# A 3x3 convolution on TensorE: products of 32 rows by 64 columns inside a strip, 32 by 32 across strips, two tiles to a phase

## The chip, the cores and the metric

The program runs on the 8 cores of one Trainium2 chip, one image of the batch on each. The metric is the device time in microseconds (us) of the slowest core. A core has five engines that run their own instruction streams and wait for one another by semaphores: TensorE (PE, with its weight loads PEld), VectorE (DVE), ScalarE (ACT), GpSimd (POOL) and SyncE (SP), which here only issues transfers (DMAs).

## The reference

Per image, 32 channels of 512x512 in f32:

```python
x = x + L0(_gn(x), ...)      # gate by 2x2 pooling, 1x1 convolution of [product, x], 7x7 attention, sigmoid
x = x + conv3x3(_gn(x), weight, padding 1) + bias     # 32 channels to 32
```

`_gn` subtracts the mean and divides by the standard deviation of each of 16 groups of two channels over the whole image. So the second line can only start when all of the first is there: its statistics need every pixel of y, the sum after the first line.

## The kernel before

The image is cut into 64 tiles of eight rows. A tile is [128, 1024]: partition 32*s + c holds channel c of strip s, and a strip is two rows of 512 pixels that lie side by side in the free dimension; four strips to a tile.

The kernel has three stages.

1. All 64 tiles are loaded once for the statistics of x (L242, and `bn_stats` at L638), from the last tile to the first.
2. Steps 0 to 72 make y: gate, 1x1 convolution (L482, L500), transposes for the channel statistics (L492), 7x7 attention (L523), product and sum (L733, L321). y stays in a ring of 26 tiles in SBUF (`xt`, XRING); the first 38 tiles (STORED) are also written to `y_scratch` (L265).
3. The 3x3 convolution (L553 to L585), from the last tile to the first, as tiles 38 to 63 are still in SBUF when it starts. SP loads the other 38 back, each into the slot of the tile 26 further on, once that one is no longer needed (`load_y`, L274 to L282).

Between stages 2 and 3 a chain of small operations on DVE, PE and ACT makes the parameters: mean and scale of each group, the weights times the scale (`c3_s`, L756, and `c3_f`, L758, the centre tap with the identity of the residual added), the row `mrow` for the image's border (L760) and the output bias.

The convolution has 32 phases. A phase takes one row of each strip (even rows in even phases, odd in odd ones) of a group of four tiles: tile j of the group goes to partitions 32*j to 32*j+31 of PSUM, strip s to bank s of the four banks of this phase (phases take turns with banks 0 to 3 and 4 to 7). Every product is 32 channels in by 32 channels out over 512 pixels (511 for the side taps). Nine taps times four tiles times four strips are 144 products a phase. They come in the order "own" row (L546), "pair" row, the other row of the same strip (L548), and "next", the row in the neighbouring strip (L549 to L551); within each, tile and strip turn, so that consecutive products fall on the 16 blocks of 32 rows by 32 columns of the array. Since a "next" product reads other partitions but adds to the same bank and partitions as products before it, PE waits there until all that went before is done:

```python
if at == 6:
    pe.wait_ge(c3_half, f + 1)
```

One f32 product shows in the trace as two LDWEIGHTS and two MATMUL records.

When a phase is done (`c3_done`), ACT takes two of its banks with the bias to SBUF (L440) and DVE the other two (L777); DVE adds the correction of the first and the last column (L783), and ACT issues four stores of 256 KB, one for each tile of the group (L445). SP's loads of y wait for `c3_done` of whole groups: `group = held // GROUP - (held % GROUP == 0)` and `2 * (GROUPS - group)`, where `held` is the tile in the slot.

Of the kernel before, what the change touches and what calls it, by code (L numbers as in the profile page):

```python
# [20 lines left out]
P = 128  # L21
# [25 lines left out]
GROUP = 4  # L47
GROUPS = TILES // GROUP
PHASES = 2 * GROUPS
# [14 lines left out]

TAPS3 = [(kind, dx) for kind in ("own", "pair", "next") for dx in (1, 0, 2)]
# [20 lines left out]
def build(nc, x, mlp_w, mlp_b, conv_wt, conv_b, att_wt, att_b, c3_wt, c3_b,  # L88
          ident_c, group_c, group_win_c, chscale_c, icentre_c, out):
    with ExitStack() as ctx:  # L90
# [39 lines left out]
        c3_s = sb("c3_s", [P, 3, 3, C])  # L130
        c3_f = sb("c3_f", [P, C])
# [80 lines left out]
        def out_rows(f, j):  # L212

            tile = (GROUPS - 1 - f // 2) * GROUP + j
            return bass.AP(out.tensor, tile * P * N + f % 2 * C * N, [[N, C], [64 * N, 2], [1, N]])
# [24 lines left out]
        def _(sp):  # L240
# [33 lines left out]
            def load_y(k):  # L274
                slot = k % XRING

                sp.wait_ge(y_out[slot], 16 * (k // XRING + 1))

                held = k + XRING
                group = held // GROUP - (held % GROUP == 0)  # L280
                sp.wait_ge(c3_done, 2 * (GROUPS - group))
                sp.dma_start(xt[:, slot, :], y_d[k]).then_inc(y_in[slot], 16)  # L282
# [45 lines left out]
        def _(act):  # L328
# [105 lines left out]
            for f in range(PHASES):  # L434
                slot, banks = f % OTRING, f % 2 * 4

                if f >= OTRING:
                    act.wait_ge(o_out[slot], 64 * (f // OTRING))
                act.wait_ge(c3_done, f + 1)
                act.activation(ot[:, slot, 0:2, :], ps[:, banks:banks + 2, :], ACT.Identity, bias=py[:, 9:10])\  # L440
                    .then_inc(out_act, 1)

                act.wait_ge(out_whole, f + 1)
                for j in range(GROUP):
                    act.dma_start(out_rows(f, j),  # L445
                                  ot[j * C:(j + 1) * C, slot, :, :].rearrange("p (a b) w -> p a (b w)", a=2))\
                        .then_inc(o_out[slot], 16)

            for slot in range(OTRING):
                act.wait_ge(o_out[slot], 64 * len(range(slot, PHASES, OTRING)))  # L450


        @block.tensor
        def _(pe):
# [88 lines left out]
            def input_row(tile, odd, kind, strip):  # L543

                if kind == "own":
                    return tile, odd, strip, 1  # L546
                if kind == "pair":
                    return tile, 1 - odd, strip, 0 if odd else 2  # L548
                if odd:  # L549
                    return (tile, 0, strip + 1, 2) if strip < SUB - 1 else (tile + 1, 0, 0, 2)  # L550
                return (tile, 1, strip - 1, 0) if strip else (tile - 1, 1, SUB - 1, 0)  # L551

            pe.wait_ge(conv_ready, 1)  # L553
            for f in range(PHASES):
                group_at, odd, banks = (GROUPS - 1 - f // 2) * GROUP, f % 2, f % 2 * 4
                if odd == 0:
                    for k in range(group_at - 1, group_at + (GROUP if f == 0 else GROUP - 1)):
                        if 0 <= k < STORED:
                            pe.wait_ge(y_in[k % XRING], 16 * (y_turn(k) + 1))
# [6 lines left out]
                for at, (kind, dx) in enumerate(TAPS3):  # L566
                    if at == 6:

                        pe.wait_ge(c3_half, f + 1)
                    for j in range(GROUP):  # L570
                        for strip in range(SUB):
                            tile, row, quarter, dy = input_row(group_at + j, odd, kind, strip)
                            lanes = slice(quarter * C, quarter * C + C)
                            w = c3_f[lanes, :] if (dy, dx) == (1, 1) else c3_s[lanes, dy, dx, :]
                            rows = mrow[lanes, :] if tile in (-1, TILES) else \
                                xt[lanes, tile % XRING, row * W:(row + 1) * W]
                            to = ps[j * C:(j + 1) * C, banks + strip, :]
                            if dx == 0:
                                rows, to = rows[:, 0:W - 1], to[:, 1:W]
                            elif dx == 2:  # L580
                                rows, to = rows[:, 1:W], to[:, 0:W - 1]
                            last = pe.matmul(to, w, rows, start=(at == 0), stop=(at == 8))  # L582
                    if at == 5:
                        last.then_inc(c3_half, 1)
# [4 lines left out]
        def _(dve):  # L589
# [44 lines left out]
            for i, n in enumerate(reversed(range(TILES))):  # L634
# [5 lines left out]
                if i == TILES // 2:  # L640
# [13 lines left out]
                    for s in range(SUB):  # L654
                        dve.tensor_copy(c3_sum[:, :, s, :], c3_rows[:, :, :]).then_inc(sums_set, 1)

# [97 lines left out]
            dve.wait_ge(sums_set, 2 + SUB)  # L754
            chain(dve.tensor_scalar(py[:, 7:8], py[:, 4:5], py[:, 5:6], None, ALU.mult))
            chain(dve.tensor_scalar(c3_s[:, :, :, :], c3_w[:, :, :, :], py[:, 5:6], None, ALU.mult))  # L756
            dve.sem_inc(agg_ready[1], 1)
            dve.tensor_tensor(c3_f[:, :], c3_s[:, 1, 1, :], centre[:, :], ALU.add).then_inc(conv_ready, 1)  # L758

            dve.tensor_scalar(mrow[:, :], zeros[:, 0:W], py[:, 4:5], None, ALU.add)  # L760
# [10 lines left out]
            for f in range(PHASES):  # L771
                slot, banks = f % OTRING, f % 2 * 4

                if f >= OTRING:
                    dve.wait_ge(o_out[slot], 64 * (f // OTRING))
# [62 lines left out]
```

## Time and profile before

| | |
|---|---|
| runs shown | 973.55 and 971.41 us, median 972.48 us |
| profiled execution | 974.1 us; span of its slowest core 971.9 us, 2.2 us less |
| spans of the 8 cores | 939.5 to 971.9 us; granted clock 0.980 to 0.995 |
| PE busy | 777.1 us (80%) in 10852 matmul records |
| DVE, ACT, POOL busy | 551.4, 311.7, 229.9 us |
| moved by DMA | 203.94 MB, mean 210 GB/s |

The page and all rows are those of core 2, the slowest, unless a group says otherwise. In the table of slices every digit is one fortieth of the span (24.3 us). The convolution runs from 609 us to 964 us, slices 26 to 40.

### The profile page before, as it was taken

The page shows a single profiled execution, that of the slowest core. Times are in us where ns is not written, and L with a number is a line of the kernel's source. Part 1 is how long each engine was busy: PE and PEld are TensorE (multiplying, and loading weights), DVE is VectorE, ACT ScalarE, POOL GpSimd, SP SyncE. Part 2 cuts the span into 40 slices and gives each one's busy share as a digit, 9 for nine tenths or more (in the row PEclk, how much of TensorE's full clock was granted, in tenths as well). Part 3 has the DMA queues.
Part 4 walks back from the last instruction along what each step waited for, and adds up shares of the span by engine and source line. Part 5 has one row for each costly group of instructions (what it writes and reads, how often), then busy time and mean ns, then how long its engine had stood idle before and what let it go on. Part 6 is the DMA issues. An engine that isn't in the chain of part 4 may idle for free.

```text
span 971.9 us, 25118 instructions; the slowest of 8 cores (939.5 to 971.9 us)
## 1 busy us (share of the span) xinstructions
PE 777.1 (80%) x10852; PEld 377.2 (39%) x10852; DVE 551.4 (57%) x815; ACT 311.7 (32%) x423; POOL 229.9 (24%) x132
## 2 busy tenths in 40 slices
PE   0000058999998998999999977999898989999996
PEld 0000024444433443443433422554544554456563
DVE  3569968899998898988998953111111111111111
ACT  0000033566665665655665654000000000001010
POOL 0000012355555454544545453000000000000000
PEclk9999999999999999999999987999999999999998
DMA  7899822689999999999999763246565755644445
GB/s 241 311 308 327 299 87 72 186 249 281 266 284 275 288 276 289 275 271 282 258 285 268 194 185 86 65 136 178 179 204 155 210 157 192 204 125 109 114 100 122
DMA packets 70771, 203.94 MB, mean 210 GB/s; under 512 B 13039, under 2 KB 21487, under 8 KB 70663
## 3 DMA queue, kind: packets, MB, share of 16 engines
q1 hardware_dynamic: 44704, 159.92, 55.8%
q10 hardware_dynamic: 25959, 42.43, 16.3%
q8 instruction: 85, 1.39, 0.6%
q14 instruction: 23, 0.19, 0.1%
HBM read 140.33 MB, written 61.98 MB: 208 GB/s over the span
## 4 chain that ended last, share of the span: by engine, by line
PE 59%; DMA 25%; issue 4%; DVE 4%; SPq 3%; ACT 2%; ACTq 2%; POOLq 0%; POOL 0%; DVEq 0%
PE ps L582 34%; DMA im<-pooled_scratch 12%; DMA xt<-x_dram 7%; PE ps L482 7%; PE ps L500 7%; PE ps L523 7%; DMA pooled_scratch<-statT 5%; PE ps L492 3%; DVE bnx L638 2%; SPq L246 2%; ACTq L373 1%; SPq L258 1%; ACT mixed L390 1%; SPq L259 1%; ACTq L234 1%
## 5 line engine op out<-in xcount | busy, mean ns | idle before, releaser
L582 PE MATMUL ps<-xt,c_s 32*32 32x511 f32 x8180 | 324.1, 607 | 19.3 <-issue 17.3
L582 PEld LDWEIGHTS ps<-xt,c_s 32*32 32x32 f32 x8180 | 166.0, 104 | 153.4 <-issue 78.1
L777 DVE TENSOR_SCALAR mixed<-ps,py 128x1024 f32<-128x1024 f32 x32 | 41.1, 1284 | 308.0 <-PE ps L582 308.0
L321 POOL TENSOR_TENSOR xt<-xt,mixed 128x1024 f32<-128x1024 f32 x64 | 150.5, 2352 | 207.0 <-DVE hmax L704 187.4
L523 PE MATMUL ps<-im,att_s 126*64 126x512 f32 x512 | 131.2, 635 | 27.3 <-DMA im<-pooled_scratch 24.5
L440 ACT ACTIVATE mixed<-ps,py 128x1024 f32<-128x1024 f32 x32 | 35.6, 1114 | 322.8 <-PE ps L582 322.8
L482 PE MATMUL ps<-xt,mix_s 128*128 128x512 f32 x256 | 129.0, 627 | 8.5 <-ACT mixed L390 8.5
L500 PE MATMUL ps<-prod,mix_s 128*128 128x512 f32 x256 | 121.6, 597 | 1.1 <-DVE prod L724 0.9
L309 POOL TENSOR_TENSOR vsum<-xt 128x512 f32<-128x512 f32 x64 | 81.5, 1273 | 164.5 <-DMA xt<-x_dram 118.1
L733 DVE SCALAR_TENSOR_TENSOR mixed<-mixed,ps 128x1024 f32<-128x1024 f32 x64 | 78.2, 1221 | 45.0 <-ACT ps L422 44.4
L390 ACT ACTIVATE mixed<-ps,px 128x1024 f32<-128x1024 f32 x64 | 71.3, 1114 | 99.9 <-PE ps L500 99.9
L638 DVE BATCH_NORM_STATS2 bnx<-xt 128x6 f32<-128x512 f32 x128 | 81.3, 683 | 35.4 <-DMA xt<-x_dram 34.7
L466 PE MATMUL ps<-px,group 128*128 128x1 f32 x2 | 0.6, 348 | 123.7 <-DVEq L603 123.7
L422 ACT ACTIVATE ps<-ps,attb 128x1024 f32<-128x1024 f32 x64 | 69.6, 1088 | 92.9 <-issue 56.6
L724 DVE SCALAR_TENSOR_TENSOR prod<-xt,px,ps 128x1024 f32<-128x1024 f32 x64 | 81.5, 1273 | 6.9 <-ACT ps L400 6.9
L482 PEld LDWEIGHTS ps<-xt,mix_s 128*128 128x128 f32 x256 | 44.1, 192 | 90.6 <-issue 90.6
L715 DVE TENSOR_REDUCE stat<-ps 128x32 f32<-128x1024 f32 x64 | 77.9, 1218 | 0.0
L716 DVE TENSOR_REDUCE stat<-ps 128x32 f32<-128x1024 f32 x64 | 77.7, 1215 | 0.0
L427 ACT ACTIVATE mixed<-xt,px 128x1024 f32<-128x1024 f32 x64 | 72.9, 1139 | 4.2 <-POOL xt L321 4.2
L492 PEld LDWEIGHTS ps<-ident,mixed 128*128 128x128 f32 x512 | 59.4, 141 | 35.2 <-issue 34.1
L523 PEld LDWEIGHTS ps<-im,att_s 126*64 126x64 f32 x512 | 32.2, 140 | 103.5 <-issue 56.8
L492 PE MATMUL ps<-ident,mixed 128*128 128x128 f32 x512 | 66.5, 273 | 0.1
(84 smaller groups left out, 408.8 us busy)
## 6 DMA issues: line engine op xcount, KB each, us to landing
im<-pooled_scratch SPq DMA_DIRECT2D x128, 451.5 KB
xt<-x_dram SPq DMA_DIRECT2D x102, 512.0 KB, 17.9
out_dram<-mixed ACTq DMA_DIRECT2D x128, 256.0 KB, 4.5
y_scratch<-xt SPq DMA_DIRECT2D x38, 512.0 KB, 16.2
xt<-y_scratch SPq DMA_DIRECT2D x38, 512.0 KB, 6.7
im<-pooled_scratch SPq DMA_DIRECT2D x128, 56.4 KB
pooled_scratch<-zeros ACTq DMA_DIRECT2D x16, 260.0 KB
pooled_scratch<-statT ACTq DMA_DIRECT2D x128, 32.0 KB, 7.1
```

The source lines that it names most:

```text
L309: pool.tensor_tensor(vsum[:, n % 2, :], xt[:, slot, 0:W], xt[:, slot, W:N], ALU.add)\
L321: pool.tensor_tensor(xt[:, slot, :], xt[:, slot, :], mixed[:, n % MRING, :], ALU.add)\
L390: act.activation(mixed[:, n % MRING, :], ps_mix.rearrange("p a n -> p (a n)"), ACT.Identity, bias=px[:, 9:10]).then_inc(mixed_done, 1)
L482: pe.matmul(ps_mix[:, r, :], mix_s[:, 1, :], xt[:, slot, r * W:(r + 1) * W], start=True, stop=False)
L492: last = pe.transpose(ps_tr[:, b // CH, b % CH * P:b % CH * P + P], mixed[:, n % MRING, b * P:(b + 1) * P], ident[:, :])
L500: last = pe.matmul(ps_mix[:, r, :], mix_s[:, 0, :], prod[:, n % 2, r * W:(r + 1) * W], start=False, stop=True)
L523: last = pe.matmul(att_banks(n)[64 * h:64 * h + 64, r, :], att_s[0:TAPS, :], im[0:TAPS, slot, h, r * SROW:r * SROW + W], start=True, stop= ...
L582: last = pe.matmul(to, w, rows, start=(at == 0), stop=(at == 8))
L638: last = dve.bn_stats(bnx[:, n, r, :], xt[:, slot, r * W:(r + 1) * W])
L715: dve.tensor_reduce(dst[:, 0], src, AX_X, ALU.max)
L724: dve.scalar_tensor_tensor(out=prod[:, new % 2, :].rearrange("p (r w) -> p r w", r=2), in0=xt[:, new % XRING, :].rearrange("p (r w) -> p r ...
L733: dve.scalar_tensor_tensor(out=mixed[:, n % MRING, :], in0=mixed[:, n % MRING, :], scalar=1.0, in1=att_banks(n).rearrange("p a n -> p (a n ...
```

## The change

- A phase is now one pair of tiles (h = 0 and 1) with both rows of each strip. PSUM partitions 64*h + 32*r + c hold channel c of output row r of tile h; the bank is still the strip, and `PHASES` is still 32.
- Inside a strip, one input row contributes to both output rows. The two weights stand side by side in `c3_in_s` ([128, 2, 3, 2, 32]), so a product is 32 channels in by 64 columns out: 2 rows, 3 taps, 4 strips and 2 tiles are 48 products.
- Across strips, row 1 of a strip goes to row 0 of the strip below, and row 0 to row 1 of the strip above, with `c3_next`: 3 taps, 4 strips, 2 tiles and 2 directions are 48 products of 32 by 32. They stand behind the wait for `c3_half`.
- ACT stores each tile's 64 partitions with one transfer of 512 KB, and before the second of a phase it waits for `c3_half` of the next phase.
- SP's load of y into the slot of an odd tile waits for `c3_done` of the phase of that tile's pair; into that of an even tile, for `c3_half` of the phase two further on.
- The weights are laid out in stage 1 at tile 32 of 64 (`c3_in`, `c3_one`, on DVE) and scaled before the convolution in one operation over 384 elements (`c3_in_s`), then two over 96 (`c3_next`). PE starts after the first of them; the second half of phase 0 waits for all.

```diff
@@ -44,9 +44,7 @@
 MRING = 10
 IMRING = 3
 OTRING = 4
-GROUP = 4
-GROUPS = TILES // GROUP
-PHASES = 2 * GROUPS
+PHASES = TILES // 2
 STORED = TILES - XRING
 LAG_TR = 1
 LAG_STAT = 2
...
-TAPS3 = [(kind, dx) for kind in ("own", "pair", "next") for dx in (1, 0, 2)]
...
@@ -127,8 +121,11 @@
         att_w = sb("att_w", [P, 64])
         att_s = sb("att_s", [P, 64])
         c3_w = sb("c3_w", [P, 3, 3, C])
-        c3_s = sb("c3_s", [P, 3, 3, C])
-        c3_f = sb("c3_f", [P, C])
+
+        c3_in = sb("c3_in", [P, 2, 3, 2, C])
+        c3_in_s = sb("c3_in_s", [P, 2, 3, 2, C])
+        c3_one = sb("c3_one", [P, 2, 3, 2, C])
+        c3_next = sb("c3_next", [P, 2, 3, C])
         c3_rows = sb("c3_rows", [C, 3, C])
         c3_sum = sb("c3_sum", [C, 3, SUB, C])
         edges = sb("edges", [P, 2])
@@ -209,10 +206,10 @@
         sums_set = sem("sums_set")
 
 
-        def out_rows(f, j):
-
-            tile = (GROUPS - 1 - f // 2) * GROUP + j
-            return bass.AP(out.tensor, tile * P * N + f % 2 * C * N, [[N, C], [64 * N, 2], [1, N]])
+        def out_rows(f, h):
+
+            tile = (PHASES - 1 - f) * 2 + h
+            return bass.AP(out.tensor, tile * P * N, [[N, 2 * C], [64 * N, 2], [1, N]])
 
         def pooled_rows(k, copy):
 
@@ -277,8 +274,10 @@
                 sp.wait_ge(y_out[slot], 16 * (k // XRING + 1))
 
                 held = k + XRING
-                group = held // GROUP - (held % GROUP == 0)
-                sp.wait_ge(c3_done, 2 * (GROUPS - group))
+                if held % 2:
+                    sp.wait_ge(c3_done, PHASES - held // 2)
+                else:
+                    sp.wait_ge(c3_half, min(PHASES + 2 - held // 2, PHASES))
                 sp.dma_start(xt[:, slot, :], y_d[k]).then_inc(y_in[slot], 16)
 
             for step in range(TILES + 2):
@@ -435,19 +434,22 @@
                 slot, banks = f % OTRING, f % 2 * 4
 
                 if f >= OTRING:
-                    act.wait_ge(o_out[slot], 64 * (f // OTRING))
+                    act.wait_ge(o_out[slot], 32 * (f // OTRING))
                 act.wait_ge(c3_done, f + 1)
                 act.activation(ot[:, slot, 0:2, :], ps[:, banks:banks + 2, :], ACT.Identity, bias=py[:, 9:10])\
                     .then_inc(out_act, 1)
 
                 act.wait_ge(out_whole, f + 1)
-                for j in range(GROUP):
-                    act.dma_start(out_rows(f, j),
-                                  ot[j * C:(j + 1) * C, slot, :, :].rearrange("p (a b) w -> p a (b w)", a=2))\
+                for h in range(2):
+
+                    if h and f + 1 < PHASES:
+                        act.wait_ge(c3_half, f + 2)
+                    act.dma_start(out_rows(f, h),
+                                  ot[64 * h:64 * h + 64, slot, :, :].rearrange("p (a b) w -> p a (b w)", a=2))\
                         .then_inc(o_out[slot], 16)
 
             for slot in range(OTRING):
-                act.wait_ge(o_out[slot], 64 * len(range(slot, PHASES, OTRING)))
+                act.wait_ge(o_out[slot], 32 * len(range(slot, PHASES, OTRING)))
 
 
         @block.tensor
@@ -540,48 +542,57 @@
                                  py[0:C, 7:8], start=True, stop=True)
             last.then_inc(par_mm[1], 1)
 
-            def input_row(tile, odd, kind, strip):
-
-                if kind == "own":
-                    return tile, odd, strip, 1
-                if kind == "pair":
-                    return tile, 1 - odd, strip, 0 if odd else 2
-                if odd:
-                    return (tile, 0, strip + 1, 2) if strip < SUB - 1 else (tile + 1, 0, 0, 2)
-                return (tile, 1, strip - 1, 0) if strip else (tile - 1, 1, SUB - 1, 0)
+            def y_row(tile, row, lanes):
+                if tile in (-1, TILES):
+                    return mrow[lanes, :]
+                return xt[lanes, tile % XRING, row * W:(row + 1) * W]
+
+            def columns(dx):
+
+                return (slice(1, W), slice(0, W), slice(0, W - 1))[dx], (slice(0, W - 1), slice(0, W), slice(1, W))[dx]
 
             pe.wait_ge(conv_ready, 1)
             for f in range(PHASES):
-                group_at, odd, banks = (GROUPS - 1 - f // 2) * GROUP, f % 2, f % 2 * 4
-                if odd == 0:
-                    for k in range(group_at - 1, group_at + (GROUP if f == 0 else GROUP - 1)):
-                        if 0 <= k < STORED:
-                            pe.wait_ge(y_in[k % XRING], 16 * (y_turn(k) + 1))
+                first, banks = (PHASES - 1 - f) * 2, f % 2 * 4
+                for k in range(first - 1, first + (3 if f == 0 else 2)):
+                    if 0 <= k < STORED:
+                        pe.wait_ge(y_in[k % XRING], 16 * (y_turn(k) + 1))
 
                 if f == 1:
                     pe.wait_ge(y_ready, 1)
                 if f >= 2:
                     pe.wait_ge(out_act, f - 1)
                     pe.wait_ge(out_dve, f - 1)
-                for at, (kind, dx) in enumerate(TAPS3):
-                    if at == 6:
-
-                        pe.wait_ge(c3_half, f + 1)
-                    for j in range(GROUP):
+
+                for row in range(2):
+                    for dx in (1, 0, 2):
+                        to, at = columns(dx)
                         for strip in range(SUB):
-                            tile, row, quarter, dy = input_row(group_at + j, odd, kind, strip)
-                            lanes = slice(quarter * C, quarter * C + C)
-                            w = c3_f[lanes, :] if (dy, dx) == (1, 1) else c3_s[lanes, dy, dx, :]
-                            rows = mrow[lanes, :] if tile in (-1, TILES) else \
-                                xt[lanes, tile % XRING, row * W:(row + 1) * W]
-                            to = ps[j * C:(j + 1) * C, banks + strip, :]
-                            if dx == 0:
-                                rows, to = rows[:, 0:W - 1], to[:, 1:W]
-                            elif dx == 2:
-                                rows, to = rows[:, 1:W], to[:, 0:W - 1]
-                            last = pe.matmul(to, w, rows, start=(at == 0), stop=(at == 8))
-                    if at == 5:
-                        last.then_inc(c3_half, 1)
+                            lanes = slice(strip * C, strip * C + C)
+                            for h in range(2):
+                                last = pe.matmul(ps[64 * h:64 * h + 64, banks + strip, to],
+                                                 c3_in_s[lanes, row, dx, :, :].rearrange("p a c -> p (a c)"),
+                                                 y_row(first + h, row, lanes)[:, at],
+                                                 start=(row == 0 and dx == 1), stop=False)
+                last.then_inc(c3_half, 1)
+
+
+                pe.wait_ge(c3_half, f + 1)
+                if f == 0:
+                    pe.wait_ge(conv_ready, 4)
+                for dx in (1, 0, 2):
+                    to, at = columns(dx)
+                    for strip in range(SUB):
+                        lanes = slice(strip * C, strip * C + C)
+                        for h in range(2):
+
+                            below, above = (strip + 1) % SUB, (strip - 1) % SUB
+                            tile = first + h - (strip == SUB - 1)
+                            pe.matmul(ps[64 * h:64 * h + C, banks + below, to], c3_next[lanes, 1, dx, :],
+                                      y_row(tile, 1, lanes)[:, at], start=False, stop=(dx == 2))
+                            tile = first + h + (strip == 0)
+                            last = pe.matmul(ps[64 * h + C:64 * h + 64, banks + above, to], c3_next[lanes, 0, dx, :],
+                                             y_row(tile, 0, lanes)[:, at], start=False, stop=(dx == 2))
                 last.then_inc(c3_done, 1)
 
 
@@ -653,6 +664,14 @@
                     dve.wait_ge(sums_set, 2)
                     for s in range(SUB):
                         dve.tensor_copy(c3_sum[:, :, s, :], c3_rows[:, :, :]).then_inc(sums_set, 1)
+                    for row in range(2):
+                        for to in range(2):
+                            dve.tensor_copy(c3_in[:, row, :, to, :], c3_w[:, 1 + row - to, :, :]).then_inc(sums_set, 1)
+
+                    dve.memset(c3_one[:, :, :, :, :].rearrange("p a b c o -> p (a b c o)"), 0.0).then_inc(sums_set, 1)
+                    dve.wait_ge(sums_set, 2 + SUB + 5)
+                    for row in range(2):
+                        dve.tensor_copy(c3_one[:, row, 1, row, :], centre[:, :]).then_inc(sums_set, 1)
 
             chain = Chain(0)
 
@@ -751,13 +770,20 @@
                                            op0=ALU.mult, op1=ALU.subtract))
             spread(1, chain, py, ps_pary)
             scale(1, chain, py, ps_pary, 0)
-            dve.wait_ge(sums_set, 2 + SUB)
+            dve.wait_ge(sums_set, 2 + SUB + 7)
             chain(dve.tensor_scalar(py[:, 7:8], py[:, 4:5], py[:, 5:6], None, ALU.mult))
-            chain(dve.tensor_scalar(c3_s[:, :, :, :], c3_w[:, :, :, :], py[:, 5:6], None, ALU.mult))
+            def flat(part):
+                return part[:, :, :, :, :].rearrange("p a b c o -> p (a b c o)")
+
             dve.sem_inc(agg_ready[1], 1)
-            dve.tensor_tensor(c3_f[:, :], c3_s[:, 1, 1, :], centre[:, :], ALU.add).then_inc(conv_ready, 1)
-
-            dve.tensor_scalar(mrow[:, :], zeros[:, 0:W], py[:, 4:5], None, ALU.add)
+            dve.scalar_tensor_tensor(out=flat(c3_in_s), in0=flat(c3_in), scalar=py[:, 5:6], in1=flat(c3_one),
+                                     op0=ALU.mult, op1=ALU.add).then_inc(conv_ready, 1)
+            dve.tensor_scalar(c3_next[:, 0, :, :], c3_w[:, 2, :, :], py[:, 5:6], None, ALU.mult)\
+                .then_inc(conv_ready, 1)
+            dve.tensor_scalar(c3_next[:, 1, :, :], c3_w[:, 0, :, :], py[:, 5:6], None, ALU.mult)\
+                .then_inc(conv_ready, 1)
+
+            dve.tensor_scalar(mrow[:, :], zeros[:, 0:W], py[:, 4:5], None, ALU.add).then_inc(conv_ready, 1)
 
             dve.wait_ge(par_mm[1], 3)
 
@@ -772,7 +798,7 @@
                 slot, banks = f % OTRING, f % 2 * 4
 
                 if f >= OTRING:
-                    dve.wait_ge(o_out[slot], 64 * (f // OTRING))
+                    dve.wait_ge(o_out[slot], 32 * (f // OTRING))
                 dve.wait_ge(c3_done, f + 1)
                 dve.tensor_scalar(ot[:, slot, 2:4, :], ps[:, banks + 2:banks + 4, :], py[:, 9:10], None, ALU.add)\
                     .then_inc(out_dve, 1)
```

## Rows read from the trace of the kernel before

**Rows 1.** The page, the chain that ended last, by line.
```profile
PE ps L582 34%; DMA im<-pooled_scratch 12%; DMA xt<-x_dram 7%; PE ps L482 7%; PE ps L500 7%; PE ps L523 7%; DMA pooled_scratch<-statT 5%; PE ps L492 3%; DVE bnx L638 2%; SPq L246 2%; ACTq L373 1%; SPq L258 1%; ACT mixed L390 1%; SPq L259 1%
```

**Rows 2.** Windows 609:861 and 861:962, core 2: length, busy per engine (records), clock, DMA share, GB/s.
```profile
609.00:861.00 252.00, 232.46 (x6242) 126.76 (x6241) 30.99 (x45) 23.39 (x21) 0.00 (x0) 0.97 0.56 169
861.00:962.00 101.00, 100.36 (x2946) 58.82 (x2945) 14.58 (x20) 11.14 (x10) 0.00 (x0) 1.00 0.47 110
```

**Rows 3.** The page, costliest groups, of the phases: busy us, mean ns | idle before.
```profile
L582 PE MATMUL ps<-xt,c_s 32*32 32x511 f32 x8180 | 324.1, 607 | 19.3 <-issue 17.3
...
L777 DVE TENSOR_SCALAR mixed<-ps,py 128x1024 f32<-128x1024 f32 x32 | 41.1, 1284 | 308.0 <-PE ps L582 308.0
```

**Rows 4.** Timeline of PE's weight loads in one phase: start, length, ..., xrecords [idle before].
```profile
871.34 0.24 PEld L582 LDWEIGHTS ps<-xt,c_s 32*32 32x32 f32 x32 [0.96 <-PE ps L582]
...
872.23 0.55 PEld L582 LDWEIGHTS ps<-xt,c_s 32*32 32x32 f32 x32 [0.32 <-issue]
873.08 0.75 PEld L582 LDWEIGHTS ps<-xt,c_s 32*32 32x32 f32 x31 [0.30 <-issue]
...
874.13 0.77 PEld L582 LDWEIGHTS ps<-xt,c_f 32*32 32x32 f32 x31 [0.25 <-issue]
874.80 5.37 PEld L582 LDWEIGHTS ps<-xt,c_s 32*32 32x32 f32 x160
881.14 0.15 PEld L582 LDWEIGHTS ps<-xt,c_s 32*32 32x32 f32 x12 [0.97 <-PE ps L582]
```

**Rows 5.** Timeline of PE in one step of stage 2.
```profile
222.66 1.94 PE L523 MATMUL ps<-im,att_s 126*64 126x512 f32 x8
224.52 1.98 PE L482 MATMUL ps<-xt,mix_s 128*128 128x512 f32 x4
...
227.22 1.88 PE L500 MATMUL ps<-prod,mix_s 128*128 128x512 f32 x4
```

**Rows 6.** The chain in order of time, pieces in the convolution: start, length.
```profile
635.22 1.94 issue
...
683.01 2.63 issue
...
730.93 3.37 issue
...
778.60 2.51 issue
```

**Rows 7.** DMA view, 609 to 861 us; the last line is of 861 to 962.
```profile
q8 instruction: 48, 0.79, 1.3%
...
out_dram<-mixed ACTq DMA_DIRECT2D x84, 256.0 KB, 5.8
xt<-y_scratch SPq DMA_DIRECT2D x38, 512.0 KB, 6.7
...
q8 instruction: 23, 0.38, 1.4%
```

**Rows 8.** Timeline of a burst of loads and of stores, issues of SP and ACT.
```profile
653.36 2.98 SPq L282 DMA_DIRECT2D xt<-y_scratch  x4
...
654.85 1.54 ACTq L445 DMA_DIRECT2D out_dram<-mixed  x2
```

**Rows 9.** Groups of instructions in stage 1.
```profile
L638 DVE BATCH_NORM_STATS2 bnx<-xt 128x6 f32<-128x512 f32 x128 | 81.3, 683 | 35.4 <-DMA xt<-x_dram 34.7
...
L655 DVE COPY c_sum<-c_rows 32x96 f32<-32x96 f32 x4 | 0.7, 234 | 0.0
```

**Rows 10.** Timeline between stage 2 and the convolution.
```profile
607.87 0.37 DVE L756 TENSOR_SCALAR c_s<-c_w,py 128x288 f32<-128x288 f32 x1
...
608.36 0.82 PE L539 MATMUL ps<-py,c_sum 32*128 32x1 f32 x6 [0.45 <-DVEq L757]
```

**Rows 11.** Timeline at the end.
```profile
965.43 2.77 ACTq L445 DMA_DIRECT2D out_dram<-mixed  x4
```

**Rows 12.** Core 1: its records of L582, kind, min/median/max ns, first and last start.
```profile
L582 PE MATMUL ps<-xt,c_f x1024: 584/587/612, 610.4 to 951.2; 32*32 32x512 f32 x171
```

## The prediction

> **What bounds the kernel now.** I read the page's chain first [rows 1]: the largest share, 34% of the span, is the products of the convolution (L582), and no other engine's work stands between them. The stretches [rows 2] show two speeds. From 861 to 962 us PE is busy 100.36 of 101 us; from 609 to 861 us it has gaps, and the clock averages 0.97. ACT and DVE take 1.28 us for their halves of a phase and then wait for PE, DVE 308 us in all [rows 3]. So the stage is PE's own, and the question is what PE waits for inside it.
>
> The first answer is the timeline of weight loads in one phase [rows 4]. It lasts from 871.34 to 881.14 us, 9.80 us for 144 products, that is nine rounds of 16 products (32 loads each). The rounds start at 871.34, 872.23, 873.08 and 874.13: 0.89, 0.85, then 1.05 us, and the five after them, 160 loads in 5.37 us, keep 1.07. The two matmul records of a product need 0.43 us each: in the 1x1 convolution four records take 1.88 us [rows 5], of which the last is 0.59 long (587 ns [rows 12]), so (1.88 - 0.59) / 3 = 0.43. A round can thus take 0.86 us, and does so only right behind the wait for `c3_half`. The loads tell why: the first round's 32 start within 0.24 us, the second's within 0.55, the third's within 0.75. I read it so: a round is 64 records of PE, and what PE can hold ahead is about that; a block's next load comes into reach only when the record of the same block a round before has ended, 0.59 us after its start and not 0.43, and the load is then no longer hidden. The Trainium skill, "TensorE: Matmul & The Clock Gate", in its table of specifications, gives a queue of 64 with weight loads pulled ahead of running matmuls; by that rule, the trace agrees, a round of 16 products fills it exactly.
>
> The second answer is in the chain's order of time [rows 6]: four "issue" pieces of 1.94 to 3.37 us in which PE waits for nothing in the kernel. 6242 records are 21.7 phases of 288, which at 9.80 would be 212 us; they took 252, so 40 us are lost before 861 us and none after. The queue "q8 instruction" [rows 7] brings 23 packets while PE runs 5891 records, 256 a packet: PE's own instructions. At 9.80 us a phase of 576 records, a packet lasts 4.4 us. The loads of y and their 6.7 us landings fall in the same stretch and end with it, four of 512 KB in one burst beside the stores [rows 7, 8]. So the packets come late behind the burst.
>
> **The change, part by part.** *Products inside a strip.* 96 products of 32 by 32 become 48 of 32 by 64, on eight blocks, each six times. A round is now 8 products, 32 records, so two rounds fit into what PE holds. No row shows a 32 by 64 product. The nearest are L523's, 64 columns on both column halves at once: eight records in 1.94 us, (1.94 - 0.59) / 3 = 0.45 a pair, its first load included [rows 5], with the loads hidden. The other bound is today's 1.05 a round. I take 0.86, since both the width and the count of records lie nearest to L523. Six rounds are 5.16 us; the last record starts 0.43 before their end and some 0.12 later for the stagger (half of the 0.24 of sixteen blocks), and behind it stands the wait, 0.59 for the record and 0.06 to the next load: 5.50 us.
>
> *Products across strips.* 48 of 32 by 32 on sixteen blocks, three rounds behind the wait, as today: 871.34 to 874.13, 2.79 us [rows 4]. New is that the next products have another shape. The nearest row is the passage from L523 to L482 [rows 5]: L523's last record starts at 224.01, L482's first at 224.52, and its four records take 0.10 longer than L500's, so 0.61 us in place of 0.43, and no block starts before the last has ended. I add 0.61: 3.40 us. The bound below is nothing, the blocks running on as today. A phase is 5.50 + 3.40 = 8.90 us against 9.80, and 32 of them 285 us.
>
> *Instructions.* A phase has 384 records, so a packet lasts 256 / 384 x 8.90 = 5.9 us in place of 4.4, and 48 packets are needed in place of 72. A packet may come 1.5 us later before PE stops. The diff's waits don't make the loads single: the even tile's slot waits for `c3_half` of two phases on, and the odd one behind it in SP's queue waits for a `c3_done` already passed, so they go in pairs, 1 MB, together with ACT's second store of 0.5 MB. That is 1.5 MB at a time in place of 3. Of the four pieces in [rows 6] the 1.5 us alone leave 0.4 to 1.9 us, 4.5 in all, and the smaller burst works the same way. I take 4 us for all stalls; bounds 0 and 40 x 48 / 72 = 27.
>
> *The queues.* ACT's new wait holds back the second store and the next eviction: `c3_half` comes 5.5 us after `c3_done`, the next eviction is due after 8.9, and PE asks for it a phase later. Covered; without the cover some 3 us. A load is issued about twelve phases before PE needs it, 100 us against 6.7 us to land. The stores at the end are two of 512 KB in place of four of 256, whose issue took 2.77 us [rows 11]: 0, bounds -1 and +2.
>
> *Stage 1.* DVE gets four copies like those of L655 (0.23 us each), a memset and two more copies, under 2 us, while it idles 34.7 us for loads of x [rows 9]. 0; 2 us if that cover were gone.
>
> *Before the convolution.* The three small products (L539) no longer wait for c_s, 0.37 us [rows 10]; the new operation has 384 elements in place of 288, some 0.5, and ends before they do, 0.82. -0.3 us. `c3_next` and `mrow` lie beside the first 4.9 us of phase 0.
>
> **The sum.** Today 353 us hold 9188 of the 9216 records, so the stage takes 354. New: 285 + 4 = 289, 65 less and 0.3. Core 2's execution of 974.1 becomes 908.8. Core 1 starts the stage later, at 610.4 us [rows 12]; 610.4 - 0.3 + 289, with core 2's 8.0 us behind the last product and the 2.2 around the span, is 909.3, and sets the time. The execution shown is 1.6 us above the median of the runs: **908 us**, 6.6% faster.
>
> **The rivals.**
> 1. *The passage between shapes is free.* For it: no row shows 32 by 32 to 32 by 64. Against: [rows 5]. 0.61 less a phase, 20 us: 888. Chance 0.07.
> 2. *Instruction packets stay late* (the pairing above: the loads are not single). For it: loads, store and the rest still meet at the half. Against: a packet lasts a third longer. 27 us in place of 4: 931. Chance 0.12.
> 3. *Loads of 64 columns don't hide.* Both parts keep 1.05 a round: 6 x 0.19 more and some 0.4 for the larger stagger, a phase of 10.44, 49 us more: 957, no change that can be told. For it: blocks share the load path, and today's rounds stretch. Against: L523. Chance 0.06.
> 4. *Slower: two row groups can't write one bank at once.* Now strip s reads row group s for bank s ("own", "pair") or one other, so a bank has one writer. In the new second part bank s takes the strip above on the even column blocks and the strip below on the odd ones. If they take turns, three rounds become six: 3 x 1.07 more a phase, 103 us: 1011, 4% slower. It decides from 2.6 us a phase ((992 - 908) / 32). Against: the column blocks end on different partitions. Chance 0.05.
>
> On the fourth, the Trainium skill, "TensorEngine Tiling (Array Packing)", Gotcha 1: PSUM Pressure, has that different row tiles can't use one PSUM bank at the same time; no run here shows whether that holds for different partitions of a bank.
>
> **How the numbers follow.** The forecast has 0.70, from 893 (no stall, half the passage) to 925 (rounds of 0.93). With rivals 1 and 2 the time is faster in 0.89 of the cases; rival 3 is within 2% (953 to 992, about what a measurement tells from no change), 0.06; rival 4 slower, 0.05. The range leaves out the last two and the ends of the others: 887 to 937.
>
> **What would show it.** Right: phases of 8.9 us late in the stage; weight loads in rounds of 0.86 in the first part; about 0.6 us between the last product across strips and the next load; q8 with about 48 packets in the stage; "issue" in the chain near 4 us and the convolution 289 us long. A round of 1.05 in the first part is rival 3, a second part over 5 us rival 4, "issue" pieces at every pair of loads rival 2. It would be wrong altogether if the clock granted in the stage fell from the 1.00 of [rows 2] with the denser array, or if a y load came too late.

## The result, and the profile after

The changed kernel takes **909.16 us** (median of 11 runs), against 977.5 us (median of 10, the two shown first among them) for the kernel before. Comparing like with like, the ratio is **0.930, 95% interval 0.926 to 0.934**: 7% faster. The forecast was 908 us and 6.6%. Both kernels have a second, slower state in some of their runs; those are left out of the ratio.

The profiled execution took 912.17 us, its span is 910.3 us on core 4. The page after; the answer to [rows 1] is its last line, and the stage's 34% are now 19 + 8 + 4:

```profile
span 910.3 us, 18920 instructions; the slowest of 8 cores (897.3 to 910.3 us)
...
PE 726.8 (80%) x7780; PEld 302.5 (33%) x7780; DVE 552.9 (61%) x823; ACT 312.5 (34%) x423; POOL 229.9 (25%) x132
...
PE ps L573 19%; DMA im<-pooled_scratch 13%; DMA xt<-x_dram 9%; PE ps L591 8%; PE ps L484 7%; PE ps L525 6%; PE ps L502 6%; DMA pooled_scratch<-statT 6%; PE ps L594 4%; PE ps L494 3%; SPq L243 2%; ACTq L231 1%; ACTq L372 1%; SPq L255 1%; ACT mixed L389 1%
```

The stretches, to be held against [rows 2]. The columns are length, busy time of PE, PEld, DVE, ACT and POOL with their records, clock, DMA share and GB/s:

```profile
616.00:850.00 234.00, 230.40 (x5026) 90.39 (x5033) 38.96 (x59) 28.95 (x26) 0.00 (x0) 1.00 0.72 200
850.00:900.00 50.00, 49.23 (x1097) 19.32 (x1082) 7.29 (x10) 5.57 (x5) 0.00 (x0) 1.00 0.58 121
```

The two speeds are gone. PE is busy 98% of both stretches, and the clock, 0.97 while y was loaded before, is 1.00 throughout. The stops of [rows 6], behind which it fell, are gone too: the longest stop left on this core is 0.35 us.

The timeline of PE's loads in one phase, the answer to [rows 4]; L573 is the products inside a strip, L591 and L594 those across:

```profile
883.70 0.23 PEld L573 LDWEIGHTS ps<-xt,c_in_s 32*64 32x64 f32 x16 [0.84 <-issue]
883.70 5.40 PE L573 MATMUL ps<-xt,c_in_s 32*64 32x512 f32 x96
...
884.18 0.18 PEld L573 LDWEIGHTS ps<-xt,c_in_s 32*64 32x64 f32 x8 [0.25 <-issue]
884.61 0.18 PEld L573 LDWEIGHTS ps<-xt,c_in_s 32*64 32x64 f32 x8 [0.25 <-issue]
885.04 0.18 PEld L573 LDWEIGHTS ps<-xt,c_in_s 32*64 32x64 f32 x8 [0.25 <-issue]
...
888.04 0.18 PEld L573 LDWEIGHTS ps<-xt,c_in_s 32*64 32x64 f32 x8 [0.25 <-issue]
889.23 0.10 PEld L591 LDWEIGHTS ps<-xt,c_next 32*32 32x32 f32 x1 [1.01 <-PE ps L573]
```

Eight loads start every 0.43 us, one batch for each batch of eight matmul records, none late, none stretched. Two such batches make a round of 0.86 us. From 883.70 to 889.23 is the first part, 5.53 us. The chain in order of time gives the whole phase:

```profile
874.91 5.41 PE ps L573 x96
883.77 5.41 PE ps L573 x96
892.63 5.41 PE ps L573 x96
```

8.86 us from one to the next, of which the second part has 8.86 - 5.53 = 3.33. On core 4, 29 of the 31 steps from one phase to the next are just that long.

### The profile page after: what moved, and what is told of

Same layout as the page of the kernel before. It is cut to its first block, busy times and chain, and to the rows that moved or that the text cites. A ratio compares the mean times of both kernels' runs of the same rounds, so it can differ in the third digit from the quotient of the medians.

```text
span 910.3 us, 18920 instructions; the slowest of 8 cores (897.3 to 910.3 us)
## 1 busy us (share of the span) xinstructions
PE 726.8 (80%) x7780; PEld 302.5 (33%) x7780; DVE 552.9 (61%) x823; ACT 312.5 (34%) x423; POOL 229.9 (25%) x132
## 4 chain that ended last, share of the span: by engine, by line
PE 54%; DMA 28%; DVE 4%; issue 4%; SPq 4%; ACT 3%; ACTq 2%; POOL 1%; POOLq 0%; DVEq 0%
PE ps L573 19%; DMA im<-pooled_scratch 13%; DMA xt<-x_dram 9%; PE ps L591 8%; PE ps L484 7%; PE ps L525 6%; PE ps L502 6%; DMA pooled_scratch<-statT 6%; PE ps L594 4%; PE ps L494 3%; SPq L243 2%; ACTq L231 1%; ACTq L372 1%; SPq L255 1%; ACT mixed L389 1%
## 5 line engine op out<-in xcount | busy, mean ns | idle before, releaser
L573 PE MATMUL ps<-xt,c_in_s 32*64 32x511 f32 (+1 forms) x3072 | 173.9, 592 | 0.3 <-issue 0.3
L525 PE MATMUL ps<-im,att_s 126*64 126x512 f32 x512 | 133.5, 646 | 33.7 <-DMA im<-pooled_scratch 31.4
L591 PE MATMUL ps<-xt,c_next 32*32 32x512 f32 (+1 forms) x1530 | 108.8, 597 | 4.0
L594 PE MATMUL ps<-xt,c_next 32*32 32x512 f32 (+1 forms) x1530 | 109.1, 598 | 0.0
L573 PEld LDWEIGHTS ps<-xt,c_in_s 32*64 32x64 f32 x3072 | 65.0, 132 | 107.0 <-issue 107.0
```

Of the source, the lines that this page charges most:

```text
L525: last = pe.matmul(att_banks(n)[64 * h:64 * h + 64, r, :], att_s[0:TAPS, :], im[0:TAPS, slot, h, r * SROW:r * SROW + W], start=True, stop= ...
L573: last = pe.matmul(ps[64 * h:64 * h + 64, banks + strip, to], c3_in_s[lanes, row, dx, :, :].rearrange("p a c -> p (a c)"), y_row(first + h ...
L591: pe.matmul(ps[64 * h:64 * h + C, banks + below, to], c3_next[lanes, 1, dx, :], y_row(tile, 1, lanes)[:, at], start=False, stop=(dx == 2))
L594: last = pe.matmul(ps[64 * h + C:64 * h + 64, banks + above, to], c3_next[lanes, 0, dx, :], y_row(tile, 0, lanes)[:, at], start=False, sto ...
```

## The experiments

All times of "the stage" below run from the first start of one of its products to the last start of one, on the slowest core of the profiled execution: 354.1 us before, 284.8 after. The time lost to stalls is that less 32 times the undisturbed phase (9.80, 8.86): 40.5 us before (30 to 41 over the eight cores), 1.3 after (at most 3.0 on any core).

### What ended the stalls: fewer records, or smaller bursts

**The changed kernel with the transfers of before.**

```diff
-                if held % 2:
-                    sp.wait_ge(c3_done, PHASES - held // 2)
-                else:
-                    sp.wait_ge(c3_half, min(PHASES + 2 - held // 2, PHASES))
+                quad = held // 4 - (held % 4 == 0)
+                sp.wait_ge(c3_done, 2 * (TILES // 4 - quad))
...
-                for h in range(2):
-                    if h and f + 1 < PHASES:
-                        act.wait_ge(c3_half, f + 2)
-                    act.dma_start(out_rows(f, h), ...)
+                for j in range(4):
+                    act.dma_start(out_quarter(f, j), ...)     # 32 partitions, 256 KB
```

> The changed kernel with the transfers of before: y loads four at a time behind c3_done of two phases, and four stores of 256 KB right behind the eviction. Theory 1 (the lost 40 us went because a phase has a third fewer PE records, so that an instruction packet may come later): phases stay 8.86 us, the stalls rise from 1 to 3 us to at most 8, ratio to before at most 0.94. Theory 2 (they went because the bursts are smaller): stalls of about 27 us, ratio about 0.957.

Measured: ratio 0.9355 (0.932 to 0.939). The products' starts, by kind (min/median/max ns, first and last start):

```profile
L573 PE MATMUL ps<-xt,c_in_s x3072: 584/587/639, 616.9 to 902.1; 32*64 32x511 f32 x124, 32*64 32x512 f32 x68
...
L594 PE MATMUL ps<-xt,c_next x1530: 587/588/612, 622.4 to 905.6; 32*32 32x511 f32 x128, 32*32 32x512 f32 x64
```

The stage is 905.6 - 616.9 = 288.7 us, 5 lost (1 to 8 over the cores). The ratio of the change itself is 0.930. With a third fewer records the old bursts do little harm.

**The kernel before with finer transfers.**

```diff
-                sp.wait_ge(c3_done, 2 * (GROUPS - group))
+                phase, turn = 2 * (GROUPS - group), (-held) % GROUP
+                if turn % 2:
+                    sp.wait_ge(c3_half, min(phase + 1 + turn // 2, PHASES))
+                else:
+                    sp.wait_ge(c3_done, min(phase + turn // 2, PHASES))
...
                 for j in range(GROUP):
+                    if j == 2 and f + 1 < PHASES:
+                        act.wait_ge(c3_half, f + 2)
```

> The kernel before with its products, but y loads one at a time, each half a phase after the last, and two of its four stores held until half of the next phase. Theory 1 (number of records): a packet still lasts 4.4 us, so half or more of the 40 us stay, ratio 0.975 to 0.995. Theory 2 (size of the bursts): stalls under 8 us, ratio about 0.965.

Measured: ratio 0.983 (0.980 to 0.987), 1.7% faster than before.

```profile
L588 PE MATMUL ps<-xt,c_s x8180: 583/587/613, 618.5 to 957.2; 32*32 32x511 f32 x154, 32*32 32x512 f32 x46
L588 PE MATMUL ps<-xt,c_f x1024: 584/587/612, 617.7 to 948.5; 32*32 32x512 f32 x171
```

957.2 - 617.7 = 339.5 us, 26 lost on this core (17 to 26 over all), in place of 30 to 41. Theory 1 stands, theory 2 has a share: with the old products, loads that really come one at a time, with half of the stores held back, take away some 15 us, and over half of the loss stays.

### What made the rounds 0.86 us

**32x64 products split in two.**

```diff
-                            for h in range(2):
-                                last = pe.matmul(ps[64 * h:64 * h + 64, banks + strip, to],
-                                                 c3_in_s[lanes, row, dx, :, :].rearrange("p a c -> p (a c)"),
+                            for part in range(4):
+                                h, r = part // 2, part % 2
+                                last = pe.matmul(ps[32 * part:32 * part + 32, banks + strip, to],
+                                                 c3_in_s[lanes, row, dx, r, :],
```

> The changed kernel, each 32x64 product as two of 32x32 (rows 0 and 1 apart): phases, banks, transfers as in the change, records per phase as before. If the width, and with it the number of records in a round, made the rounds 0.86 us: rounds of 1.05 to 1.07 in the first part again, a phase of 9.7 to 9.9 us, the convolution 310 to 317 us without stalls, ratio 0.955 to 0.975. If the order of phases or the fewer patterns of reading made it: a phase of 8.9 us or less, ratio 0.93.

Measured: ratio **1.009** (1.005 to 1.012), so nothing of the gain is left, and the kernel is 0.9% slower than before. Late in the stage an undisturbed phase is 9.80 us. Its first part, in the timeline of loads:

```profile
919.53 6.29 PEld L574 LDWEIGHTS ps<-xt,c_in_s 32*32 32x32 f32 x192
...
926.79 0.10 PEld L592 LDWEIGHTS ps<-xt,c_next 32*32 32x32 f32 x1 [0.96 <-PE ps L574]
```

7.26 us where the 32x64 form has 5.53: 192 loads in 6.29 us are six rounds of 1.05. So the layout of the phase, its banks and its reading of both rows earn nothing; the width does, and with it the number of records in a round: the two changed together. The expectation of the total missed, though. It gave the stage 310 to 317 us without stalls and a ratio of at most 0.975; the stage took 364, and 51 us were lost to stalls on the slowest core (38 to 51). The stops of PE with nothing in the kernel to wait for are only 23.7 us of it (us in total, times, longest):

```profile
PE ps L574 <- issue: 23.7, 22, 2.2
```

The transfers here are the change's own. They help a kernel with 576 records a phase not at all: 51 us lost, against 40 with bursts of four and 26 with single loads. SP's timeline in the changed kernel shows that the loads are not single:

```profile
639.39 0.80 SPq L281 DMA_DIRECT2D xt<-y_scratch  x2
```

Loads go in pairs, at each `c3_half`, the moment at which ACT is let go to issue its second store.

The stores have a part of their own. The last load of y is issued at 852.2 us in the kernel of split products; behind it only outputs are stored, two transfers of 512 KB a phase. The stretch below is to be held against the second of [rows 2], where four of 256 KB were stored a phase:

```profile
865.00:964.00 99.00, 93.26 (x2668) 51.05 (x2643) 13.11 (x18) 10.03 (x9) 0.00 (x0) 1.00 0.49 102
```

2668 records are 9.3 phases, 91 us at 9.80, so 8 us were lost in 99 with no load running (7 to 9 on every core); the kernel before lost 1 in 101. With this many records the stores of the change make PE's stops worse, not better. They are larger, and the second is held back to the half. The kernel with finer transfers also holds stores back, but of 256 KB, and lost 2 to 4 us in its last 104, so the size is the likelier part. No run changed it alone here.

**Side taps over half the columns, in the kernel before and in the changed one.**

```diff
                             if dx == 0:
-                                rows, to = rows[:, 0:W - 1], to[:, 1:W]
+                                rows, to = rows[:, 0:HW2 - 1], to[:, 1:HW2]
                             elif dx == 2:
-                                rows, to = rows[:, 1:W], to[:, 0:W - 1]
+                                rows, to = rows[:, 1:HW2], to[:, 0:HW2 - 1]
```

(The changed kernel has the same cut in `columns`.)

> The kernel before, with the side taps (dx 0 and 2) over 255 columns in place of 511; the centre taps stay whole, so the output lacks the side taps' part in the right half. Records per round are the same 64. If a round of 16 blocks is long because a block's next load waits for the end of the same block's record a round before (a record ends 0.16 us after its columns): a short round is 0.21 + 0.21 + 0.19, about 0.62 us, a phase about 7.1 us. If PE can't start more than 32 loads in 1.05 us whatever the length: all rounds stay 1.05, a phase 9.8 us.

> The changed kernel with the same cut of the side taps to 255 columns. By the first theory the short rounds of eight 32x64 blocks take 0.43 us: the first part is 3.6 us in place of 5.33, a phase about 6.3. If loads came at 32 in 1.05 us at most, a short round of 16 loads would take 0.53 us and the first part 4.0.

Both kernels leave out the side taps' part in the right half of the image. Each ran once: 963.63 us for the first, 896.28 for the second. The whole phases missed both expectations: 7.1 and 6.3 us were expected, and the stage divided by 32 is 10.7 and 8.3 us. Stops of PE lie between, for a reason below; the rounds can be read where no packet is late. The kernel before with short side taps, loads in phase 0 (its first two rounds, whole and short, begin at 611.13 and 612.02):

```profile
611.13 0.23 PEld L582 LDWEIGHTS ps<-xt,c_f 32*32 32x32 f32 x32
...
612.02 3.50 PEld L582 LDWEIGHTS ps<-xt,c_s 32*32 32x32 f32 x159 [0.32 <-issue]
616.06 0.24 PEld L582 LDWEIGHTS ps<-xt,c_s 32*32 32x32 f32 x32 [0.54 <-PE ps L582]
```

The part takes 616.06 - 611.13 = 4.93 us, and within 0.02 us the same on all eight cores. With whole side taps it takes 6.63: in the trace of before its first load starts at 609.11, that behind the wait at 615.74. That is 1.70 less over four short rounds, 0.43 each, 1.05 to 0.62 as the first theory has it. And 159 loads in 3.50 us are 45 a us, where 32 in 1.05 were to be the most. So PE has no such limit on starting loads.

The changed kernel with short side taps, the chain late in the stage:

```profile
839.72 3.71 PE ps L574 x96
846.01 1.86 PE ps L574 x37
848.26 2.44 PE ps L574 x51
854.64 3.71 PE ps L574 x96
```

Undisturbed, 96 records end in 3.71 us in place of 5.41: again 1.70 over four rounds, 0.86 to 0.43. Sixteen loads in 0.43 us is faster than 0.53, the rival's bound. What the phases lost is in the pieces between: here no y is loaded any more, yet two phases take 14.92 us and not 12.6. The instruction queue over 845 to 885 us of this kernel, and two of the six stops of PE that the chain has there:

```profile
q8 instruction: 8, 0.13, 1.2%
...
852.87 1.06 issue
...
867.64 1.22 issue
```

Eight packets came in 40 us, one in 5.0 us, with the stores of outputs alone beside them, and PE stopped six times for 0.4 to 1.2 us. I read it as instructions coming too late again, at 5.0 us a packet where they were in time at 5.9.

### What a phase still spends beyond its rounds

In the changed kernel a phase has nine rounds, 7.7 us, and takes 8.86. Two gaps make most of the difference: the wait for `c3_half`, and the passage back to 32x64.

**Two phases interleaved.**

```diff
-            for f in range(PHASES):
+            for f in range(0, PHASES, 2):
+                inside(f)          # 32x64, increments c3_half
+                inside(f + 1)
+                across(f)          # waits for c3_half >= f + 1, 32x32, increments c3_done
+                across(f + 1)
...
-                if held % 2: ...
+                sp.wait_ge(c3_done, min(PHASES + 1 - (held + 1) // 2, PHASES))
```

> The changed kernel with two phases interleaved: inside(f), inside(f+1), across(f), across(f+1), so that the shape of products changes once a phase and not twice, and the wait for c3_half is long satisfied where it stands. In the trace of the changed kernel the wait costs 0.72 us from the last record's start to the next record's, the change of shape 0.51. If these two are what a phase spends beyond its rounds: two phases take 16.9 us in place of 17.7, 13 us less in all, ratio to before 0.917. If the rounds of 1.05 us that come when across(f+1) follows across(f) without a wait take it back: 17.5 us or more, ratio 0.927 to 0.93.

Measured: ratio 0.9215 (0.918 to 0.925), between the two forecasts. The chain shows the phases where the first theory put them:

```profile
860.39 10.47 PE ps L570 x192
...
877.36 10.47 PE ps L570 x192
```

16.97 us for two phases in place of 17.72. The gain is given back in part at the end. In the changed kernel the last product starts at 900.9 and the span ends at 910.3, 9.4 us later. Here:

```profile
L592 PE MATMUL ps<-xt,c_next x1530: 583/588/613, 629.1 to 893.8; 32*32 32x511 f32 x127, 32*32 32x512 f32 x65
...
core 4: 905.0 us, clock 0.983
```

11.2 us. The last two phases end 3.2 us apart, and ACT, which issues the stores of the first, isn't free for its half of the second:

```profile
892.80 3.11 ACTq L444 DMA_DIRECT2D out_dram<-mixed  x2
896.01 1.11 ACT L436 ACTIVATE mixed<-ps,py 128x1024 f32<-128x1024 f32 x1 [3.63 <-issue]
```

Its copy starts 2.26 us behind the last product's start; in the changed kernel it is 0.68 (2.07 to 2.34 against 0.68 to 0.69 over the cores). These 1.6 us are nearly all of the 1.8; little is left for stores that meet, which the expectation of the next run names as the cause.

**The last two phases as in the change.** The loop above stops at PHASES - 2, and the last two run inside, across, inside, across. The changed kernel ran beside it.

> The interleaved kernel with its last two phases as in the change (inside, across, inside, across), so that the stores of the last two phases don't meet at the end. In the interleaved kernel the core ends 11.0 us after the last product's start, in the changed one 9.4. If the end is the stores: 1.6 us less behind, 0.8 more in the phases, about 1 us less than the interleaved one and 9 to 11 less than the changed one. If not: no gain over the interleaved kernel.

> The changed kernel itself, for the comparison with the interleaved ones on the same chip: ratio 0.926 to 0.934.

Measured: 898.85 us, ratio **0.920** (0.916 to 0.924), against 908.95 us and 0.930 (0.927 to 0.934) for the changed kernel on the same chip: 10 us faster, the intervals apart.

```profile
L592 PE MATMUL ps<-xt,c_next x1530: 586/587/614, 620.9 to 884.1; 32*32 32x511 f32 x127, 32*32 32x512 f32 x65
...
core 4: 893.5 us, clock 0.993
```

The end is back to 9.4 us. This version beats both kernels. Against the plain interleaved one the ratios, 0.920 and 0.9215, are within each other's intervals; only the traces tell the two apart.

## Why the prediction was right, and where its steps were off

| step | forecast | measured |
|---|---|---|
| a round of 32x64 products | 0.86 us | 0.86 us |
| first part, to the first load across | 5.50 us | 5.53 us |
| second part, with the passage | 3.40 us | 3.33 us |
| phase | 8.90 us | 8.86 us |
| stalls | 4 us | 1.3 us (at most 3.0) |
| start of the convolution | -0.3 us | -0.4 us |
| behind the last product's start | as before (8.7 us, or 8.0 behind its end) | 9.4 us |
| the stage | 289 us | 285 us |
| start of the stage on the slowest core | 610.1 us | 616.1 us |

**The rounds.** The reason given, that PE holds about 64 records and one round of sixteen blocks is 64, fits every run. With whole taps rounds are 0.86 us wherever they have 32 records; with 64 they take 1.05, but for the first two behind a wait (0.89 and 0.85 in [rows 4]). With half the columns a round shrinks by what the reason says, which a limit on the rate of loads doesn't allow. It remains a reading: no run varied the number of records held, and none set 32 records in a round apart from products of 64 columns. Rival 3 is out.

**The passage and the wait.** 0.61 us were taken from L523 and L482: 0.51 from the last record's start to the next, and 0.10 for slower records behind it. The last record across starts at 883.19 and the next load at 883.70, again 0.51 later; behind it only 0.05 are lost, as the second batch of loads follows after 0.48 in place of 0.43. Rival 1, a free passage, is out. So is rival 4: the second part, 3.33 us with the passage, has no room for six rounds. Two row groups do write one bank at once, on different partitions, at no cost that the trace shows. The Trainium skill, "TensorEngine Tiling (Array Packing)", Gotcha 1: PSUM Pressure, has that different row tiles can't do so; where their partitions of the bank differ, the measured 3.33 us decide against it.

**The stalls.** The number was in its bounds, the reasoning behind it half right; that the 4 us came close to the 1.3 is in part luck. That a packet may come later (5.9 us of work each, not 4.4) does nearly all: with the transfers of before the changed kernel still loses only 5 us, and the kernel before with single loads still 26 on its slowest core. The step "the smaller burst works the same way" failed. The pairs with a store at the half did nothing for 576 records a phase (51 us lost). With 384 they leave 1.3 in place of 5.

The sum of 4 us also counted too little. It took 1.5 us off each of the four pieces of [rows 6], which are 10.5 of the 40 us. The chain has twelve more pieces of "issue" between 0.11 and 1.29 us in the same stretch, 7.7 us together, and the other 22 us are no stops: phases around them ran longer than 9.80. One cause of that went unsaid, the clock. Behind each of the four stops of [rows 6] it was granted at the lower of its two levels, 1.2 GHz in place of 2.4:

```profile
639.00:641.00 2.00, 2.00 (x58) 0.85 (x33) 0.00 (x0) 0.00 (x0) 0.00 (x0) 0.50 0.03 10
687.00:689.00 2.00, 2.00 (x37) 0.69 (x41) 0.00 (x0) 0.00 (x0) 0.00 (x0) 0.50 0.73 291
735.00:737.00 2.00, 1.91 (x27) 0.29 (x32) 0.00 (x0) 0.00 (x0) 0.00 (x0) 0.50 0.25 94
782.00:784.00 2.00, 1.93 (x39) 0.46 (x33) 0.00 (x0) 0.00 (x0) 0.00 (x0) 0.50 0.38 145
```

What it cost shows in a phase with such a stretch and no stop, set beside one late in the stage:

```profile
638.30 11.27 PE ps L582 x272
...
871.34 9.76 PE ps L582 x268
```

That is 1.5 us, four times some 6 us (an estimate). So the clock is the smaller part of the loss: core 3, where it stayed at 1.00 through the stage, lost 30 us all the same. Nor did every long stop bring it down: on core 5 it stayed at 1.00 behind one of 3.05 us. Why the other phases ran longer stays open. After the change the clock never fell inside the stage.

**The small ones.** The parameters: from the start of L755's operation, 607.62, to the first product, 609.11, were 1.49 us; after, 615.04 to 616.12, 1.08. The new operation lasts 0.62 us and not 0.5, and is still covered:

```profile
615.04 0.21 DVE L774 TENSOR_SCALAR py<-py 128x1 f32<-128x1 f32 x1
615.36 0.74 PEld L541 LDWEIGHTS ps<-py,c_sum 32*128 32x128 f32 x6 [0.87 <-DVEq L778]
...
615.41 0.62 DVE L779 SCALAR_TENSOR_TENSOR c_in_s<-c_in,py,c_one 128x384 f32<-128x384 f32 x1 [0.16 <-DVE py L774]
```

The end was costed at nothing and took 0.7 us more. With four stores of 256 KB in the changed kernel it is 914.6 - 905.6 = 9.0 us, so some 0.4 of the 0.7 is the size of the stores; the eight cores agree within 0.1 us in each kernel, in one execution each.

**What the total owes to chance.** The stage came out 4 us shorter than forecast, and on the slowest core it began 6 us later than taken over from the trace of before. Over the cores the stage began at 587 to 610 us before and 604 to 617 us after, but at 597 to 607 in the second profile of the same changed kernel. That is the spread between executions of stages 1 and 2, which the change hardly touches; one profile of each can't separate the two microseconds that DVE got in stage 1. The profiled execution was forecast at 909.3 us and took 912.17. The agreement of 908 with 909 is closer than the steps deserve; the phase, within 0.04 us, is what the rows really fixed.

## What to carry to other kernels

Where small products turn over the blocks of the array, count the records between two uses of the same block: here a round of 64 took 1.05 us and the round of 32 that replaced it 0.86. A wider product that halves the records can so pay although the records themselves are no shorter (0.43 us each before and after). Where the chain has gaps of "issue" and the instruction queue brings a packet for every 256 records, look whether instructions come late: here fewer records cured it and thinner transfers only in part, and the larger stores made it worse where the records stayed. What is meant to pace transfers has to be checked against the waits already passed. Products of two shapes ran best in long stretches of one shape, with the last stretch kept short, as the engine that issues the stores of one phase also has to empty the next.

## What the runs showed of the hardware

- A bank of PSUM took results of two row groups at once, on different groups of 32 partitions, without loss of speed: 3.33 us for three rounds with the passage behind them.
- A change from 32x32 to 32x64 products took 0.51 us from the last record's start to the next load. Three rounds with it behind them took 3.33 us, three without it 2.79 [rows 4].
- Instructions can come late with only output stores running. With short side taps one packet came every 5.0 us in the changed kernel, with stops. In the kernel before with short side taps, from 880 to 940 us, 3680 records (loads and products) in 60 us are 256 in 4.2 us, also with stops. The kernel before lost 1 us in 101 at 4.4 us a packet, the one of split products 8 in 99 at the same rate, and the interleaved version next to nothing at 5.7 (8.5 us and 384 records a phase). The kernels that stopped at 4.4 and 5.0 have stores of 512 KB, the other at 4.4 has stores of 256 KB, so the size of the stores is a likely part of the difference; no run changed it alone at short side taps, and none ran without stores.
